# First layer: industry steps 1 to 7 divided into two halves of the columns

### Which function is being tuned?

```python
h = x @ W
agg = jnp.einsum('ben,bnf->bef', alpha, h)
beta = jax.nn.sigmoid((h @ a_gn)[:, None, :] + (agg @ a_ge)[:, :, None])
all_he = beta[..., None] * h[:, None, :, :] + (1.0 - beta[..., None]) * agg[:, :, None, :]
industry = jnp.einsum('nm,bmf->bnf', adj / deg, x @ W_ind)
all_he = jax.nn.elu(all_he)
g = jnp.einsum('bne,benf->bnf', coefs1, all_he)
pair = jnp.stack([industry, g], axis=2)
coefs2 = jax.nn.softmax(attn_scores(pair), axis=-1)
out = jnp.einsum('bnk,bnkf->bnf', coefs2, pair)
```

### What does the change do?

Block 0 of the industry product stays whole in step 5. Each of the blocks 1 to 7 is divided in two: columns 0 to 255 of both column halves in one step, columns 256 to 511 in the next. Before, block m was in step 5 + 3m. Now its halves are in steps 3 + 3m and 4 + 3m, and the step 5 + 3m has none. The last half is in step 25 (before: step 26), and ScalarE's copy of the sum moves from step 27 to step 26. The multiplications are the same.

```diff
-            def industry(m):
-                last = each_half(ps_c[:, halves[1]], xw[:, m, :], [adj_t[:, m, c] for c in halves],
-                                 start=(m == 0), stop=(m == NT - 1))
-                if m == NT - 1:
+            def industry(m, first, count):
+                last = each_half(ps_c[:, HALF + first * P:HALF + (first + count) * P], xw[:, m, :],
+                                 [adj_t[:, m, q * HALF + first * P:q * HALF + (first + count) * P] for q in range(2)],
+                                 start=(m == 0), stop=(m == NT - 1 and first + count == TPH))
+                if m == NT - 1 and first + count == TPH:
                     last.then_inc(S["ind_raw"], 1)
...
-                if s >= LAG + 2 and (s - LAG - 2) % APART == 0 and (s - LAG - 2) // APART < NT:
-                    industry((s - LAG - 2) // APART)
+                if s == LAG + 2:
+                    industry(0, 0, TPH)
+                t, w = divmod(s - LAG - 3, APART)
+                if 0 <= t < NT - 1 and w < 2:
+                    industry(t + 1, 2 * w, 2)
...
-                if s == LAG + 3 + APART * (NT - 1):
+                if s == LAG + 2 + APART * (NT - 1):
                     after("ind_raw")
                     fn(ind[:], ps_c[:, halves[1]], ACT.Copy).then_inc(S["ind_out"], 1)
```

### What does the profiler show before the change?

The page is one execution under the profiler, slowest core; times in us unless marked ns, Lnnn a source line. Parts: engine busy times, 40 slices in busy tenths (PEclk is TensorE's granted clock), DMA queues, the critical chain, the costliest instruction groups (busy, mean ns, idle before and its releaser), DMA issues.

```text
span 427.6 us, 7897 instructions; the slowest of 8 cores (421.3 to 427.6 us)
## 1 busy us (share of the span) xinstructions
PE 379.7 (89%) x3078; PEld 196.2 (46%) x3078; DVE 314.1 (73%) x573; ACT 303.3 (71%) x475; POOL 163.3 (38%) x140
## 2 busy tenths in 40 slices
PE   7847999999996879999999999999987999689694
PEld 7734334333342344454445444544333465466353
DVE  4578999999766888686868686868216774784783
ACT  4668999999834678777777677768435756965882
POOL 3103799999910554444444444444200000000003
PEclk9968999999996899999999999999999999699888
DMA  5861000000000000000000000000000000000001
GB/s 118 254 155 21 1 2 0 0 2 0 1 2 1 0 2 2 2 2 0 2 2 2 2 2 0 2 2 2 2 0 2 0 2 2 0 2 2 1 2 25
DMA packets 9332, 6.56 MB, mean 15 GB/s; under 512 B 7120, under 2 KB 8272, under 8 KB 9296
## 3 DMA queue, kind: packets, MB, share of 16 engines
q1 hardware_dynamic: 9296, 6.07, 5.7%
HBM read 5.81 MB, written 0.26 MB: 14 GB/s over the span
## 4 chain that ended last, share of the span: by engine, by line
PE 52%; DVE 8%; ACT 6%; issue 3%; DVEq 0%; POOL 0%
PE bank L870 13%; PE bank L716 12%; PE bank L689 9%; PE bank L728 3%; PE bank L1504 3%; DVE l_prob L661 2%; ACT l_prob L1665 2%; ACT l_prob L1671 2%; PE bank L1489 2%; PE bank L902 2%; PE bank L887 1%; DVE l_pt L708 1%; PE bank L1463 1%; PE bank L935 1%; PE bank L863 1%
## 5 line engine op out<-in xcount | busy, mean ns | idle before, releaser
L679 POOL TENSOR_SCALAR l_prob<-l_prob,l_rowinv 128x1024 f32<-128x1024 f32 x64 | 71.7, 1120 | 92.1 <-DVE l_rowinv L675 90.3
L668 ACT ACTIVATE l_prob<-l_prob,l_negmax 128x1024 f32<-128x1024 f32 x72 | 82.7, 1151 | 30.5 <-DVE l_negmax L661 30.5
L661 DVE CUSTOM_DVE_ANT_0 l_prob<-bank,mask 128x1024 f32<-128x1024 f32 x72 | 87.6, 1217 | 13.4 <-PE bank L870 12.2
L163 POOL TENSOR_TENSOR l_r<-l_r,l_ex 128x1024 f32<-128x1024 f32 x32 | 75.8, 2395 | 20.1 <-ACT l_ex L541 20.0
L708 DVE COPY l_pt<-bank 128x512 f32<-128x512 f32 x72 | 49.5, 687 | 35.0 <-PE bank L689 34.8
L689 PEld LDWEIGHTS bank<-ident,l_prob 64*128 64x128 f32 x1152 | 44.4, 138 | 53.6 <-issue 34.1
L870 PE MATMUL bank<-y,xt 64*128 64x512 f32 x256 | 64.1, 619 | 1.6 <-DVE y L1015 1.0
L701 ACT ACTIVATE l_pt<-bank 128x512 f32<-128x512 f32 x72 | 42.5, 591 | 22.6 <-PE bank L689 22.4
L689 PE MATMUL bank<-ident,l_prob 64*128 64x64 f32 x1152 | 49.8, 225 | 6.9 <-DVE l_pt L708 5.2
L716 PE MATMUL bank<-l_pt,twin 128*64 128x512 f32 x224 | 52.2, 598 | 0.0
L535 ACT ACTIVATE l_r<-l_zc,l_nagg 128x1024 f32<-128x1024 f32 x32 | 36.6, 1145 | 5.1 <-DVE l_zc L377 5.0
(11 more groups left out here) (293 smaller groups left out, 555.2 us busy)
## 6 DMA issues: line engine op xcount, KB each, us to landing
pairs<-in_adj_dram SPq DMA_DIRECT2D x4, 1024.0 KB, 19.5
l_ww<-in_L_gnn_Wh_dram SPq DMA_DIRECT2D x2, 256.0 KB, 17.5
x<-in_x_dram SPq DMA_DIRECT2D x1, 256.0 KB, 2.9
l_r<-in_L_gnn_H_dram SPq DMA_DIRECT2D x1, 256.0 KB, 3.9
l_wo<-in_L_gnn_W_out_dram SPq DMA_DIRECT2D x1, 256.0 KB, 16.2
out_dram<-x SPq DMA_DIRECT2D x1, 192.0 KB, 2.4
l_w_in<-in_L_gnn_W_dram SPq DMA_DIRECT2D x2, 32.0 KB, 2.8
l_fcw<-in_L_gnn_fcW_dram SPq DMA_DIRECT2D x2, 32.0 KB, 6.3
```

What stands on the lines that cost most here:

```text
L163: nc.gpsimd.tensor_tensor(r[s % 4][:], r[s % 4][:], ex[s % 2][:], ALU.add).then_inc(S["t_done"], 1)
L661: self.nc.vector.tensor_tensor_reduce(out=self.prob[i % 4][:], in0=score, in1=mask, scale=-1.0, scalar=3.0e38, op0=ALU.add, op1=ALU.min, a ...
L668: self.nc.scalar.activation(self.prob[i % 4][:], self.prob[i % 4][:], ACT.Exp, bias=self.negmax[:, c], scale=-1.0, accum_out=self.rowsum[: ...
L679: self.nc.gpsimd.tensor_scalar(self.prob[i % 4][:], self.prob[i % 4][:], self.rowinv[:, i % 4:i % 4 + 1], 1.0, ALU.mult, ALU.mult).then_in ...
```

### How long did it take before?

| what | value |
|---|---|
| median of three runs | 427.9 us (425.41 to 438.83) |
| profiled execution, its own time | 429.63 us |
| its slowest core, first to last instruction | 427.6 us |
| TensorE busy, whole span | 379.7 us (89%) |
| VectorE busy | 314.1 us (73%) |
| ScalarE busy | 303.3 us (71%) |
| GpSimd busy | 163.3 us (38%) |
| loop of the first layer, about | 44 to 121 us of the span |
| TensorE, VectorE, ScalarE, GpSimd busy in 77.6 to 85.0 us (7.40 us) | 7.29, 7.09, 7.22, 7.04 us |
| granted TensorE clock in that stretch | 1.00 |

### What was predicted before the run?

VectorE paces the first layer's loop at 2.33 us per `u`; 0.05 us gained in each of five periods, perhaps 0.15 lost in each of the last two, within 0.3 us of nothing on 427.9: 427.8 us, range 425.6 to 429.6.

### Did it help?

Slower: a run takes 0.6% more time than it did.

The changed kernel takes 429.52 us (median of 22 runs), beside 426.93 us for the kernel before, run beside it. The ratio is 1.006, with a 95% interval of 1.0044 to 1.0076: slower by about 2.6 us, clear of noise. The forecast was 427.8 us and no difference; the time lies 1.7 us above it, inside the stated range (425.6 to 429.6), but the difference isn't nothing. In some executions the cores of one die show a lower granted clock and take longer; these are left out of every ratio and of every mean over executions.

What follows compares the result with a forecast made beforehand.

Steps and rivals of the forecast that it cites:

- a TensorE step with half a block: First layer's loop: estimated at 2.57 us, between 2.14 without industry product and 3.00 with a whole block.
- the five periods of three steps: First layer's loop: TensorE's 0.13 us lateness goes, but two 2.57 us steps follow; 0.05 us left in each period.
- within 0.3 us of nothing: Whole kernel: the forecast's sum of gains and costs from dividing the product, on 427.9 us.
- the last two periods: End of the first layer's loop, without degree sums: TensorE may cost 0.15 us in each.
- a period of 7.45 us before: Three loop steps, lengthened by GpSimd's `r` 0.27 us late and `u` 0.13 us later through TensorE's late coefficients.
- strongest way to the other side: Loop: a half costs TensorE 2.75 us a step, seven periods grow 0.3 us each, giving 430 us; no separate chance.

### Why was the prediction wrong?

The change divides seven blocks of TensorE's industry product into halves and spreads them over two loop steps each. The loop is followed here by its product `u`, which VectorE makes once in each step (32 in all).

The main cause: the change moved VectorE by 0.2 us against GpSimd, and so a tiny operation that it doesn't touch came to lie behind a GpSimd addition. In step 27 VectorE floors the eight degrees of each partition with a tensor_scalar. Before, on the slowest core, this began at 102.23 us, 0.04 us ahead of an addition on GpSimd, and took 0.17 us. After, it began at 99.97, with an addition under way since about 99.79, and lasted to 102.16, when that addition had ended: 2.19 us. With the floor made by a reduction at the same place, and the halves kept, it took 0.16 us, the time from the third `u` to the last fell from 75.02 to 71.71 us (71.95 before the change), and the kernel took 425.8 us instead of 429.5.

The account of the 3.07 us, by the time from the third product `u` to the last, mean of eight cores:

| what | how measured | us |
|---|---|---|
| the divided product and the sooner copy themselves | 71.95 before, 71.71 changed with the floor as a reduction | -0.24 |
| the floor held by GpSimd | 71.71, and 73.75 with the floor as it was and TensorE kept busy | +2.04 |
| TensorE's clock | 73.75, and 75.02 for the change alone | +1.27 |

Point by point:

- Right: a TensorE step with half a block takes 2.57 us by the estimate, 2.56 measured, and the five periods of three steps in which ScalarE sums degrees shrink by 0.05 us each (37.24 to 37.00 us together). Until the 24th `u`, before and after are equal within 0.1 us. What was forecast for the divided product by itself, within 0.3 us of nothing, is what the loop shows with the hold away, -0.24 us.
- Half right: in the last two periods, in which ScalarE sums no degrees, TensorE was to come late in the second half's wake, by an estimated 0.15 us each. The first of them, which ends ahead of the floor, grew by 0.16 us (7.12 to 7.28), and the distance between its last two `u` by 0.23 (2.33 to 2.56). The second (24th `u` to the 27th), with the floor as a reduction, shrank by 0.17 us instead (7.46 to 7.29).
- A reading that was a little off: for a period of 7.45 us before, the forecast named GpSimd 0.27 us late and TensorE 0.13, which over three steps of 2.33 makes 7.39. The late `u` comes 2.67 us after the one ahead of it, so GpSimd's lateness cost 0.34 us and not 0.27. The outcome doesn't hang on it.
- Wrong, and this is the step that failed: TensorE's lateness in the last periods was written down as its own size, "TensorE may cost 0.15 us each", and the sum closed there, with nothing for what the shift does to VectorE's other work. Times were added as if each operation kept its length at whatever moment it began. The sum never asked what VectorE runs next to GpSimd, though the trace before showed GpSimd adding almost without a pause, 7.04 us of 7.40, and had the floor squeezed in 0.04 us ahead of an addition. That it lay there before was luck. A shift of 0.22 us, from 0.04 us ahead of an addition to 0.18 us into one, became a wait of 2 us.
- Missed with it: while VectorE stood still, TensorE idled 2.46 us, and its granted clock then was 0.64 and 0.51 in two stretches of 2 us (104 to 108 us), mostly at 1.2 GHz. With eight spare matmuls in that gap the clock stayed at 1.00 and the loop was 1.27 us shorter. The page TensorE: Matmul & The Clock Gate of the Trainium skill, Part 1, says that the gate goes by how busy the array has been of late; the trace agrees. With the floor as a reduction the wait of TensorE at that place is 0.42 us, and the granted clock stayed at 1.00. The whole kernel with the spare matmuls took 429.9 us, and the mean of its cores was 0.5 us below that of the change alone (425.4 and 425.9): there the gain shows at most in part.
- The strongest way to the other side, a half that costs TensorE 2.75 us a step and so 0.3 us in each of seven periods, gave 430 us, near the 429.5 measured, but for a reason that the traces refute: a step with a half took 2.56 us, and the seven periods up to the 24th `u` together lost nothing (52.16 before, 52.09 after).
- ScalarE's copy, one step sooner, plays no part: with it put back alone the loop stayed at 75.02 us and the kernel took 430.2 us.
- The hold doesn't depend on the industry product. In the kernel before, with only floor and reciprocal put behind `u`, the floor lasted 0.85 us, to the end of the addition under way, and the loop grew by 0.97 us (0.68 by the longer floor, the rest, by estimate, the two operations themselves, which no longer lay in a wait); the kernel took 428.1 us, 1.0048 of before (1.0023 to 1.0073).

What stays open: what the divided product is worth by itself in the whole kernel. With the reduction the slowest core takes 0.9975 of before (0.9942 to 1.0008), which includes no difference; the mean of the eight cores is 422.0 us (10 executions) beside 423.0 before, 1.0 us less with a standard error of 0.3. The loop's -0.24 us accounts for a quarter of that. The rest lies behind the loop, in code that is the same: in the profiled executions that part was 1.6 us shorter (305.9 instead of 307.5, mean of the cores), of which 0.35 directly behind the last `u`, where VectorE's next product came after 4.95 instead of 5.30 us. Why, no run shows.

### What carries over to other kernels?

In a loop where GpSimd works without a pause, ask of every VectorE operation whether it can be held by it, and how far its start is from the start of a GpSimd instruction: a small shift anywhere ahead may cost almost the whole length of that instruction (here 0.22 us of shift cost 2.0 of 2.4 us). A long duration of a tiny operation is the mark of it; here 2.19 us for 8 numbers per partition, counted as busy and not as a wait. Give such an operation a form that isn't held (here the reduction), and compare kernels by the distance between repeated instructions, which showed the one bad step at once where the time of the slowest core scatters by 4 us from execution to execution (427.5 to 431.4 us).

### What did the runs show of the hardware that was not expected?

- The wait for GpSimd stands in the length of VectorE's own instruction, not in its idle time: 0.17, 0.85 and 2.19 us for the same 128x8 tensor_scalar, each ending within 0.1 us of the end of the addition under way when there was one.
- An idle time of 2.46 us on TensorE was followed by four microseconds at a granted clock of 0.64 and 0.51, though TensorE had been busy almost without a gap for 50 us (50.2 of the 51 us from 50 to 101 us). One of 1.08 us, in the kernel before with the floor behind `u`, was followed by a granted clock of 1.00 and matmuls of the usual length (1.09 us for sixteen of 128 columns, 1.03 for a fold).
